# Local attention in two layers: value product on column halves with v as weights, scores on row halves

### What is the reference?

```python
# 8 heads of 64, windows of 128 tokens; each window sees itself and the one before
q = l2norm(q) * qs;  k = l2norm(k) * ksc
q, k = rotary_xpos(q, k)
bk, bv = look_around(bk), look_around(bv)             # 256 keys a window
sim = jnp.einsum('bhwid,bhwjd->bhwij', bq, bk)        # scores
sim = jnp.where(mask, -jnp.finfo(sim.dtype).max, sim)
attn = jax.nn.softmax(sim, axis=-1)
out = jnp.einsum('bhwij,bhwjd->bhwid', attn, bv)      # value product
x = x + o @ wo
```

### Which lines change?

Scores: q and k are no longer stacked. Of each head's three products of high and low parts (64 rows each), those of the even head lie in rows 0 to 63 of the array, those of the odd head in rows 64 to 127, one after the other in the program. The product of the two low parts, which the stacked form had, is gone. Value product: v (64 columns) is the weight and PT the moving operand; even heads write partitions 0 to 63 of the bank and odd heads 64 to 127, so the output comes already turned. The reciprocals of the row sums are spread to 64 columns a head by GpSimd (`spread`), turned by TensorE (`turn_r`, in the place of `turn_o`), copied by ScalarE, and multiplied in by VectorE in one instruction instead of two. What followed the value product comes one step earlier.

```diff
-STEPS2 = U + 14
+STEPS2 = U + 13
...
-                w.wait_ge(S[f"stk1{n % 2}"], STACKED[1] * (n // 2 + 1))
-                w.wait_ge(S[f"stk0{n % 2}"], STACKED[0] * (n // 2 + 1))
-                for h in range(4 * q, 4 * q + 4):
-                    c, k = h // 2, bank["scores", n, q, h % 2]
-                    w.wait_ge(*read_out(former["scores", n, q, h % 2]))
-                    dst = PS[:, k, (c % 2) * 256 + c0:(c % 2) * 256 + c1_]
-                    pe.matmul(dst, qq[:, h % 2, c, :], kkh[:, side, h % 2, c, :], start=True, stop=False)
-                    ins = pe.matmul(dst, qq[:, h % 2, c, :], kkl[:, side, h % 2, c, :], start=False, stop=True)
-                    if h % 4 >= 2:
-                        ins.then_inc(S["p4"], 1)
+                w.wait_ge(S["qkh"], 2 * n + 2)
+                w.wait_ge(S["qkl"], 2 * n + 2)
+                for par in range(2):
+                    w.wait_ge(*read_out(former["scores", n, q, par]))
+                for c in (2 * q, 2 * q + 1):
+                    for i, (a, b) in enumerate(((0, 0), (1, 0), (0, 1))):
+                        for par in range(2):
+                            rows = slice(64 * par, 64 * par + 64)
+                            ins = pe.matmul(PS[:, bank["scores", n, q, par], (c % 2) * 256 + c0:(c % 2) * 256 + c1_],
+                                            qT[a][rows, c, :], kT[b][rows, side, c, :], start=i == 0, stop=i == 2)
+                            if c % 2 and i == 2:
+                                ins.then_inc(S["p4"], 1)
...
-                for i in range(4):
-                    h = 4 * q + i
+                for c in (2 * q, 2 * q + 1):
                     for s in sides:
                         v = n % NV if s == n % 2 else (n - 1) % NV
-                        ins = pe.matmul(PS[:, k, 64 * i:64 * i + 64], PT[:, h, s * 128:(s + 1) * 128], vv[:, v, h, :],
-                                        start=s == sides[0], stop=s == sides[-1])
+                        for par in range(2):
+                            ins = pe.matmul(PS[64 * par:64 * par + 64, k, c * 128:(c + 1) * 128], vv[:, v, 2 * c + par, :],
+                                            PT[:, 2 * c + par, s * 128:(s + 1) * 128],
+                                            start=s == sides[0], stop=s == sides[-1])
...
-            def turn_o(n):
-                k = bank["oT", n]
-                w.wait_ge(S["on"], 2 * n + 2)
-                w.wait_ge(*read_out(former["oT", n]))
+            def turn_r(n):
+                k = bank["rT", n]
+                w.wait_ge(S["rob"], n + 1)
+                w.wait_ge(*read_out(former["rT", n]))
                 for c in range(4):
                     ins = pe.transpose(PS[:, k, c * 128:(c + 1) * 128],
-                                       oS[:, 2 * c:2 * c + 2, :].rearrange("p h d -> p (h d)"), ident[:, :])
+                                       rob[:, 2 * c:2 * c + 2, :].rearrange("p h d -> p (h d)"), ident[:, :])
...
+            def rT_out(n):
+                w.wait_ge(S["p7"], n + 1)
+                w.wait_ge(S["oTl"], n)
+                act.activation(flat(oF[:, :, :]), PS[:, bank["rT", n], :], ACT.Copy).then_inc(S["rT"], 1)
+
             def oT_hi(n):
-                w.wait_ge(S["p7"], n + 1)
+                w.wait_ge(S["on"], n + 1)
                 w.wait_ge(S["p8"], n)
-                act.activation(flat(oT[0][:, :, :]), PS[:, bank["oT", n], :], ACT.Copy).then_inc(S["oTh"], 1)
+                act.activation(flat(oT[0][:, :, :]), flat(oF[:, :, :]), ACT.Copy).then_inc(S["oTh"], 1)
...
+            def o_norm(n):
+                w.wait_ge(S["p6"], 2 * n + 2)
+                w.wait_ge(S["rT"], n + 1)
+                dve.tensor_tensor(flat(oF[:, :, :]), PS[:, bank["pv", n], :], flat(oF[:, :, :]),
+                                  ALU.mult).then_inc(S["on"], 1)
...
+            def spread(n):
+                w.wait_ge(S["ro"], n + 1)
+                w.wait_ge(S["p7"], n)
+                pool.tensor_copy(rob[:, :, :], ro[:, :].unsqueeze(2).broadcast_to([128, 8, 64])).then_inc(S["rob"], 1)
...
-            def stack(n, i):
...
-                for par, own, other in ((0, lo_, hi_), (1, hi_, lo_)):
-                    for a, rows in enumerate((own, other)):
-                        if i:
-                            for dst, src in ((kkh, kh), (kkl, kl)):
-                                sp.dma_start(dst[rows, n % 2, par, :, :].bitcast(F32),
-                                             src[own, :, :].bitcast(F32)).then_inc(S[f"stk1{n % 2}"], 16)
-                        else:
-                            sp.dma_start(qq[rows, par, :, :].bitcast(F32),
-                                         qT[a][own, :, :].bitcast(F32)).then_inc(S[f"stk0{n % 2}"], 16)
```

More of the change, by code:

```diff
@@ L98, in live @@
         return 0 <= t - d < U
-    if live(8):
-        yield "wo", t - 8
     if live(7):
-        yield "oT", t - 7
+        yield "wo", t - 7
+    if live(6):
+        yield "rT", t - 6
+    if live(10) and (t - 10) % 2:
+        yield "zT", t - 10
+    if live(6):
+        yield "pv", t - 6
     if live(11) and (t - 11) % 2:
-        yield "zT", t - 11
-    if live(6):
-        yield "pv", t - 6, 0
+        yield "gate", (t - 11) // 2, 0
+        yield "up", (t - 11) // 2, 0
     if live(12) and (t - 12) % 2:
[L109 to L112, removed]
+        yield "w2", t - 13
     if live(5):
@@ L115, in psum_order2 @@
         yield "turn", t - 5, 1
-    if live(6):
-        yield "pv", t - 6, 1
+    if live(11) and (t - 11) % 2:
+        yield "gate", (t - 11) // 2, 1
+        yield "up", (t - 11) // 2, 1
     if live(12) and (t - 12) % 2:
[L119 to L122, removed]
+        yield "w2", t - 12
     if live(5):
@@ L125, in psum_order2 @@
         yield "turn", t - 5, 3
-    if live(12) and (t - 12) % 2:
-        yield "gate", (t - 12) // 2, 2
-        yield "up", (t - 12) // 2, 2
+    if live(11) and (t - 11) % 2:
+        yield "gate", (t - 11) // 2, 2
+        yield "up", (t - 11) // 2, 2
     if live(4):
@@ L146, in psum_order2 @@
         yield "hT", t - 1
-    if live(11) and (t - 11) % 2 == 0:
-        yield "zT", t - 11
+    if live(10) and (t - 10) % 2 == 0:
+        yield "zT", t - 10
     if live(0) and t < NG:
@@ L256, in build @@
         qT = pair("qT", [4, 128])
[L257 to L261, removed]
+        kT = [sb("kT" + p, [2, 4, 128], dt=F32R) for p in "hl"]
         vv = sb("vv", [NV, 8, 64])
@@ L268, in build @@
         ro = sb("ro", [8])
-        oS = sb("oS", [8, 64])
+        rob = sb("rob", [8, 64])
+        oF = sb("oF", [4, 128])
         oT = pair("oT", [4, 128])
@@ L304, in read_out @@
                 return S["x2"], n + 1
-            if what == "oT":
-                return S["oTl"], n + 1
+            if what == "rT":
+                return S["rT"], n + 1
             if what == "zT":
@@ L309, in read_out @@
             if what == "pv":
-                return S["on"], 2 * n + i[0] + 1
+                return S["on"], n + 1
             if what in ("gate", "up"):
@@ L340, in build @@
         SPLITS = 2 * half
-        STACKED = (64, 128)
         LOADED = 16 * 3
@@ L466, in pv @@
                 sides = [n % 2] if first_win(n) else [1 - n % 2, n % 2]
-                k = bank["pv", n, q]
+                k = bank["pv", n]
                 w.wait_ge(S["pt"], 4 * n + 2 * q + 2)
                 w.wait_ge(S["v"], n + 1)
-                w.wait_ge(*read_out(former["pv", n, q]))
-                for i in range(4):
-                    h = 4 * q + i
+                w.wait_ge(*read_out(former["pv", n]))
+                for c in (2 * q, 2 * q + 1):
                     for s in sides:
                         v = n % NV if s == n % 2 else (n - 1) % NV
-                        ins = pe.matmul(PS[:, k, 64 * i:64 * i + 64], PT[:, h, s * 128:(s + 1) * 128], vv[:, v, h, :],
-                                        start=s == sides[0], stop=s == sides[-1])
+                        for par in range(2):
+                            ins = pe.matmul(PS[64 * par:64 * par + 64, k, c * 128:(c + 1) * 128], vv[:, v, 2 * c + par, :],
+                                            PT[:, 2 * c + par, s * 128:(s + 1) * 128],
+                                            start=s == sides[0], stop=s == sides[-1])
                 ins.then_inc(S["p6"], 1)
-            def turn_o(n):
-                k = bank["oT", n]
-                w.wait_ge(S["on"], 2 * n + 2)
-                w.wait_ge(*read_out(former["oT", n]))
+            def turn_r(n):
+                k = bank["rT", n]
+                w.wait_ge(S["rob"], n + 1)
+                w.wait_ge(*read_out(former["rT", n]))
                 for c in range(4):
                     ins = pe.transpose(PS[:, k, c * 128:(c + 1) * 128],
-                                       oS[:, 2 * c:2 * c + 2, :].rearrange("p h d -> p (h d)"), ident[:, :])
+                                       rob[:, 2 * c:2 * c + 2, :].rearrange("p h d -> p (h d)"), ident[:, :])
```

(156 more changed lines are left out.)

3 lines of the change are left out of this document (removed).

### Where does the old version spend its time?

One profiled execution on the slowest core, in us unless ns is written; L12 is line 12 of the kernel. 1 busy time (PEld: TensorE's weight loads), 2 busy tenths in 40 slices (PEclk: granted clock), 3 DMA queues, 4 the chain that ended last, 5 costly groups with the idle time before them and its releaser, 6 DMA issues.

```text
span 3162.5 us, 67715 instructions
## 1 busy us (share of the span) xinstructions
PE 3041.8 (96%) x22436; PEld 2870.2 (91%) x22436; DVE 2242.3 (71%) x6843; ACT 2327.7 (74%) x5301; POOL 1561.3 (49%) x1524
## 2 busy tenths in 40 slices
PE   7999748999999999999999999999999999999998
PEld 6888637899999999999999899999999999999998
DVE  3989956777777777777777567766666767666663
ACT  5989836777777777777777677777777777777774
POOL 2323134555555555555555455555555555555543
PEclk9999969999999999999999999999999999999999
DMA  2242034444444444544444545444444444444441
GB/s 91 65 171 77 28 98 112 116 113 117 109 102 115 105 108 110 117 108 105 113 107 96 135 118 159 110 104 104 104 109 109 110 109 104 105 104 106 111 103 34
DMA packets 262511, 333.57 MB, mean 105 GB/s; under 512 B 40978, under 2 KB 159508, under 8 KB 261140
## 3 DMA queue, kind: packets, MB, share of 16 engines
q1 hardware_dynamic: 262164, 329.25, 42.3%
HBM read 77.33 MB, written 42.05 MB: 38 GB/s over the span
## 4 chain that ended last, share of the span: by engine, by line
PE 90%; DVE 3%; SPq 2%; issue 2%; DMA 1%; ACT 1%; POOL 1%; DVEq 0%; POOLq 0%; ACTq 0%
PE ps L393 45%; PE ps L475 13%; PE ps L367 9%; PE ps L461 7%; PE ps L449 4%; PE ps L450 4%; PE ps L436 3%; PE ps L484 2%; SPq L1468 1%; PE ps L413 1%; PE ps L502 1%; PE ps L354 0%; PE ps L539 0%; PE ps L538 0%; DVE Sm L1060 0%
## 5 line engine op out<-in xcount | busy, mean ns | idle before, releaser
L740 ACT ACTIVATE Sm<-Sm,nb,sc 128x256 f32<-128x256 f32 (+1 forms) x1024 | 597.6, 588 | 0.8
L1060 DVE CUSTOM_DVE_ANT_0 Sm<-ps,mask 128x256 f32<-128x256 f32 (+1 forms) x1024 | 369.0, 417 | 169.6 <-PE ps L450 167.5
L475 PE MATMUL ps<-vv,PT 128*128 128x64 f32 x4032 | 478.4, 272 | 0.0
L475 PEld LDWEIGHTS ps<-vv,PT 128*128 128x128 f32 x4032 | 470.4, 192 | 0.0
L393 PE MATMUL ps<-zTh,W1h 128*128 128x256 f32 (+1 forms) x1408 | 409.1, 291 | 0.0
L718 ACT ACTIVATE sq<-ps 128x512 f32<-128x512 f32 x256 | 152.9, 597 | 348.0 <-PE ps L393 348.0
L1133 DVE SCALAR_TENSOR_TENSOR Gl<-ps,vecs,Gl 128x256 f32<-128x256 f32 (+1 forms) x384 | 173.4, 479 | 330.3 <-PE ps L393 284.8
L393 PE MATMUL ps<-zTl,W1h 128*128 128x256 f32 (+1 forms) x1408 | 397.2, 282 | 0.0
L393 PE MATMUL ps<-zTh,W1l 128*128 128x256 f32 (+1 forms) x1408 | 391.7, 278 | 0.0
L1206 POOL TENSOR_TENSOR rs<-rs,mhalf 128x16 f32<-128x16 f32 x128 | 372.3, 2908 | 0.0
L1292 POOL TENSOR_TENSOR uTl<-Gl,uTh 128x512 fp32r<-128x512 f32 (+1 forms) x192 | 212.8, 1108 | 322.0 <-ACT uTh L789 184.8
(11 more groups left out here) (184 smaller groups left out, 8806.6 us busy)
## 6 DMA issues: line engine op xcount, KB each, us to landing
kkh<-kh SPq DMA_DIRECT2D x512, 128.0 KB, 2.4
kkl<-kl SPq DMA_DIRECT2D x512, 128.0 KB, 2.4
qq<-qTh SPq DMA_DIRECT2D x256, 128.0 KB, 2.4
qq<-qTl SPq DMA_DIRECT2D x256, 128.0 KB, 2.4
tb<-tab SPq DMA_DIRECT2D x128, 128.0 KB, 2.5
xc<-x SPq DMA_DIRECT2D x32, 256.0 KB, 3.0
rwkv_scratch<-rw SPq DMA_DIRECT2D x32, 256.0 KB, 2.6
rk<-rwkv_scratch SPq DMA_DIRECT2D x64, 128.0 KB, 2.6
```

The source lines that it names most:

```text
L475: ins = pe.matmul(PS[:, k, 64 * i:64 * i + 64], PT[:, h, s * 128:(s + 1) * 128], vv[:, v, h, :], start=s == sides[0], stop=s == sides[-1])
L740: act.activation(Sm[:, h, c0:c1_], Sm[:, h, c0:c1_], ACT.Exp, bias=nb[:, h:h + 1], scale=sc[:, n % 4, h:h + 1], accum_out=sm[:, n % 2, h:h ...
L1060: dve.tensor_tensor_reduce(Sm[:, h, c0:c1_], PS[:, bank["scores", n, q, h % 2], (h // 2 % 2) * 256 + c0:(h // 2 % 2) * 256 + c1_], mask[:, ...
```

### How fast was the old version?

| what | value |
|---|---|
| median of the timed runs | 3162.67 us |
| the profiled execution's own time | 3164.78 us |
| its span in the profile | 3162.5 us |
| mean granted TensorE clock | 0.983 |
| TensorE matmul busy (PE) | 3041.8 us, 96% of the span, 22436 instructions |
| TensorE weight load busy (PEld) | 2870.2 us, 91% |
| VectorE busy (DVE) | 2242.3 us, 71% |
| ScalarE busy (ACT) | 2327.7 us, 74% |
| GpSimd busy (POOL) | 1561.3 us, 49% |
| share of the chain that ended last: PE | 90% |
| of it the value product, line L475 | 13% |
| of it the scores, lines L449 and L450 | 4% and 4% |

### Faster or slower?

New time over old: 0.974, so faster.

| | before | after |
|---|---|---|
| median of the timed runs | 3162.85 us | 3081.31 us (3080.91 to 3081.75, 4 runs) |
| ratio, 95% interval | | 0.974 (0.9723 to 0.9757) |
| span of the profiled execution | 3162.5 us | 3079.1 us |
| matmul busy | 3041.8 us | 2933.8 us |
| ScalarE busy | 2327.7 us | 2383.2 us |

The kernel is 81.5 us faster (3162.85 - 3081.31). The forecast was 3018 us: the side was right, and the gain a little over half of the 145 us forecast.

What follows compares the result with a forecast made beforehand. TensorE was taken to bound the kernel: 3163 us, less 283 for the two products, plus 123 for changes of array shape and 15 for ScalarE, gives 3018 us, range 2890 to 3235 us.

Steps and rivals of the forecast that it cites:

- TensorE sets the time where the change acts: Middle of the layers: TensorE busy for all 46 us, ScalarE 35.4, VectorE 34.7, so changes to TensorE's stream show in the end.
- The value product takes 1.73 us a block instead of 3.46, as the two halves work at once: Value product on TensorE: 32 instructions on alternating column halves, two at once, each at 0.108 us; 1.73 us a block.
- The scores take 12 turns instead of 16: Scores on TensorE: 24 instructions of 64 rows, paired on two row halves, take 1.44 us a block instead of 1.92.
- The four transposes of the reciprocals cost what those of o did: TensorE's stream: four transposes of the reciprocals replace the four of o, with no change in time.
- Eight changes of array shape a block at 0.12 us: TensorE's stream: the array changes shape eight times a block, estimated at 0.12 us each with a drain, 123 us in all.
- ScalarE's smaller slack costs 15 us: ScalarE gets one more 128x512 copy a block and has less slack, put at 15 us.
- The stacking copies lie off the path: The removed stacking copies and their waits were taken to lie off the path, so no gain was counted.
- The other side: the halves do not overlap, 3378 us: TensorE: scores 123 us more, value product gains nothing, shape changes cost 92 us; about 3378 us. Chance of slower: 0.27.

### Why was the prediction right in its direction and gave nearly twice the gain?

The main cause of the measured 81.5 us: two instructions of the value product now work at once on the two column halves. A group of 16 takes 1.02 us instead of 1.73. With the halves one after the other in the program, and nothing else altered, the kernel took 3200.15 us, slower than the 3162.85 before; with the old scores put back and the new value product alone it took 3106.83, and with the new scores alone 3167.04. So the value product carries the gain, and the scores alone are no gain. The two do not add up to 81.5 us: 57 us come with the value product alone, and the other 25 or so only when the new scores stand beside it, with which the stacking copies and TensorE's waits for them go.

Point by point:

- *TensorE sets the time where the change acts.* Right before the change: it was busy for all of 46 us. No longer quite right after it: 45.19 of 46, and VectorE has 10% of the chain that ended last where it had 3%.
- *The value product takes 1.73 us a block instead of 3.46, as the two halves work at once.* Right for the turns: the two of a pair start 6 ns apart and each pair 109 ns after the last. The Trainium skill, "TensorE: Matmul & The Clock Gate", Part 3, says that matmuls on different tiles of the array run concurrently, with about 4 ns of issue for each tile; the trace agrees in substance, with 2 to 8 ns.
- *The scores take 12 turns instead of 16.* Right: 12 pairs of 0.117 us. But without their two changes of shape they would have won about 0.5 us a block, and with them they lose 0.24.
- *The four transposes of the reciprocals cost what those of o did.* Right: 0.44 us in both kernels.
- *Eight changes of array shape a block at 0.12 us.* This is the step that failed most: the term of the sum was mis-sized. In the trace a score group pays 0.2 us going in and 0.15 to 0.2 coming out, a value group 0.15 going in and 0.14 more than before coming out. That makes 1.36 us a block instead of 0.96: the turns are 2.24 us fewer (1.72 in the value product, 0.52 in the scores), and the stream is really 0.88 us shorter. With it TensorE's stream is shorter by 0.88 us a block, 113 us, instead of the 160 us that the sum had (283 - 123). The error came from pricing the change of shape by one late start, read at a change of line and data type within one shape, and some allowance; in the trace two starts are late, the first in the new shape and the one behind it. Taking two of the eight away by putting both score groups together brought the time to 3021.85 us, the 3018 us of the forecast, though by another way. The Trainium skill, "TensorEngine Tiling (Array Packing)", Key Properties, says that a change of tiling mode, unlike a change of tile, drains the engine; the trace fits that: the starts around it are 0.2 us apart instead of 0.12, and for the scores those behind it as well.
- *ScalarE's smaller slack costs 15 us.* The size was too small and the engine the wrong one. VectorE, not ScalarE, is what TensorE waits for before it turns z: two blocks take 0.54 us (second layer) to 0.84 us (first layer) more than TensorE's stream, 44 us in all. The change put the low part of o and the reciprocals between the scores and the rotation whose banks TensorE wants next. Moving the rotation ahead of them gave only about 9 us (3072.48): the wait went from the turn of z to the value product. This fits a limit by the length of VectorE's run behind the scores and not by one place in it; no run made that run shorter.
- *The stacking copies lie off the path.* Wrong where the pipeline fills. There TensorE waited 19 us for them (15.5 and 3.7 us) before the change, and at the change of layer another 6.0 us for a copy of weights. With the new scores alone these waits are gone and the kernel is only 3 us slower, although two blocks take 0.5 us more in the steady part, 33 us in all. With the new value product and the old scores TensorE waits 31 us for the copies, 7 us of it in the steady second layer. So their removal gave time that the forecast did not count.
- *The other side: the halves do not overlap, 3378 us.* It did not come. Even one half after the other overlaps partly, so the kernel took 3200 us and not more.

The sum as the runs have it: 113 us off TensorE's stream, less 44 us of waits on VectorE, is 69 us, which is what the steady pace shows (0.92 us off 42.57 and 1.22 off 40.92, times 32 each). The other 13 us come from the fill, the change of layer and the last steps. There the copies and the 6.0 us wait are gone and one step of the pipeline fewer is run, and the granted clock from 424 to 630 us was 0.95 instead of 0.88; how the 13 us divide was not measured. Against the forecast, TensorE's stream was 47 us too short in the sum (160 against 113), the waits 29 us too short (15 against 44), and the other 13 us were not in it: that this last miss made up for part of the first two was luck.

### What carries over to other kernels?

Two matmuls with only 64 rows or 64 columns of weights each can share the array, and the saving is the whole turn of one, even in float32. But a trip into the other shape and back costs 0.3 to 0.4 us, so gather all such matmuls of a step into one run: 12 pairs in two trips lost 0.24 us a block here, and in one trip won 0.1. When TensorE is shortened, look for the engine whose run frees its PSUM banks, and look at its whole run, not only at the one instruction that the wait names. Copies that are hidden in the steady state can still cost where the pipeline fills.

### What did the runs show of the hardware that was not expected?

- As the starts are spaced, matmuls of one half are not kept behind those of the other: with eight on one column half ahead of eight on the other in the program, the ninth started 6 ns after the fifth, before the sixth (879 ns against 983). On row halves, with six ahead of six, the seventh started 6 ns after the third and 0.11 us before the fourth. The Trainium skill, "TensorE: Matmul & The Clock Gate", Part 3, says that matmuls start and end strictly in program order; the starts here differ, and the measurement decides.
- A float32 value instruction took a turn of 0.108 us on average with 128 columns of weights and 64 moving (1.73 us for 16), and 109 ns with 64 columns of weights and 128 moving: swapping the operands alone gave nothing, only sharing the array did.
- Taking away one trip into the other shape, with the same instructions, was worth 0.34 us a block, and 59 us of 3081 in all.
